# An embedding, attention and top-2 expert kernel on one core: twelve expert tiles taken from the rows of the first eleven units

## The diff under test

A second, smaller table is made before the rows of the last units are known. After unit 10 (eleven units) TensorE sums `cum` into `full_ps`; VectorE divides the counts by 128 without rounding up and makes a table of the first 12 such full tiles (`tab0`, lists written in iteration 20). SyncE loads their rows once the scatters of units 0 to 10 have landed. The table of the other 83 tiles leaves those 12 out, and its VectorE steps are spread over the first tiles (j = 1, 2, 3, 4 and 7) instead of standing ahead of the first tile.

So that the two stages can overlap, the tile buffers no longer lie in `pad_rows` and `rr`, but in a new `work` area over attention buffers. `xs` has 16 buffers instead of 12; `ysb` keeps 12. TensorE also gets matmuls on constants (`keep_busy`, 512 columns each): 6 at its start and 9 in each of the last six iterations. GpSimd's program keeps its order: all row scatters, then all result scatters.

```diff
+EARLY = 12
+EARLY_UNITS = 11
+assert EARLY <= -(-(EARLY_UNITS * W * TOP - E * (P - 1)) // P)
...
-        R = 12
+        R = 16
+        Y = 12
         XT = 4
...
+        work = sb("work", [P, 21 * W])
+        def in_work(at, size):
+            return work[:, at:at + size]
+        qk = in_work(0, 4 * W).rearrange("p (b q w) -> p b q w", b=2, q=2)
...
+        xs = in_work(0, R * ROW).rearrange("p (a d) -> p a d", a=R)
...
@@ SyncE
+            def early_rows():
+                for b in range(BUFS):
+                    sp.wait_ge(rows_out[b], 16 * TOP * U * ((EARLY_UNITS - 1 - b) // BUFS + 1))
+                sp.wait_ge(sc_made, UNITS)
+                sp.wait_ge(v_ready, UNITS)
...
-            row = first_row(0)
+            def load_rows(j, row):
+                if j >= R:
+                    y_landed(sp, j - R)
+                sp.dma_start(xs[:, j % R, :], xs_dram[bass.ds(row, P), :]).then_inc(loaded[j % R], 16)
+            sp.wait_ge(early_ready, 2)
+            early_rows()
+            for j in range(EARLY):
+                load_rows(j, first_row(j))
+            sp.wait_ge(tab_ready, 2)
+            row = first_row(EARLY)
             rows_complete()
-            for j in range(TILES):
+            for j in range(EARLY, TILES):
+                load_rows(j, row)
...
@@ VectorE
+            def early(ins):
+                k0[0] += 1
+                ins.then_inc(early_step, 1)
+                dve.wait_ge(early_step, k0[0])
+            def full_tiles():
+                dve.wait_ge(rk_made, EARLY_UNITS + 1)
+                early(V.tensor_copy(full_i[:], full_ps))
+            def early_ends():
+                early(V.tensor_scalar(full_i[:], full_i[:], P.bit_length() - 1, None, ALU.logical_shift_right))
+                early(V.tensor_copy(fullf[:], full_i[:]))
+                early(V.tensor_tensor_scan(full_end[:], onesf[:], fullf[:], 0.0, ALU.mult, ALU.add))
+                early(V.tensor_scalar(passed[:, 0, :], full_end[:], tileno[:, 0:1], None, ALU.is_le))
+                early(V.tensor_tensor(passed[:, 1, :], passed[:, 0, :], fullf[:], ALU.mult))
+                early(V.tensor_reduce(tab0[:], passed[:], AXX, ALU.add))
...
+            def early_lists():
+                dve.wait_ge(early_made, 1)
+                V.tensor_copy(tab_e[:, 2:EARLY + 2], tab_ps[0:1, 0:EARLY]).then_inc(early_ready, 1)
+                V.tensor_copy(tab_b[:, 0:EARLY], tab_ps[0:1, P:P + EARLY]).then_inc(early_ready, 1)
...
+                if t - 6 == EARLY_UNITS + 2:
+                    early_tiles()
...
+                    if t - 6 == EARLY_UNITS:
+                        full_tiles()
+                    if t - 6 == EARLY_UNITS + 1:
+                        early_ends()
...
+                if t == UNITS + 4:
+                    early_lists()
...
-            dve.wait_ge(tab_ready, 2)
+            dve.wait_ge(early_ready, 2)
...
             for j in range(TILES + 3):
                 if j + 1 < TILES:
                     copy_weights(j + 1, e[j + 1])
+                if j + 2 == EARLY:
+                    dve.wait_ge(tab_ready, 2)
...
                     gate(j - 1)
+                if j == 1:
+                    late_ends()
+                if j == 2:
+                    late_passed()
+                if j == 3:
+                    late_sums()
+                if j == 4:
+                    late_tiles()
+                if j == 7:
+                    late_lists()
                 if 0 <= j - 3 < TILES:
                     add_bias(j - 3, e[j - 3])
@@ TensorE
+            LATE_AT = 6
+            def keep_busy(into, count):
+                for _ in range(count):
+                    M(into.rearrange("p (a l) -> p a l", l=P), ones_bf[:], ones_bf[:, None, :].broadcast_to([P, 4, P]),
+                      start=True, stop=True)
...
+                if u == EARLY_UNITS:
+                    for k in range(TOP):
+                        for s in range(U):
+                            M(full_ps, ones_bf[:], cum[:, k, s, :], start=(k + s == 0), stop=(k + s == 2))
...
             for t in range(UNITS + LAST):
+                if t > UNITS:
+                    keep_busy(bank[6] if t == UNITS + 1 else bank[3], 4)
                 if on(3):
                     out_project(t - 3)
                 if on(1):
                     project(t - 1)
                     project_v(t - 1)
+                if t > UNITS:
+                    keep_busy(bank[6] if t == UNITS + 1 else bank[3], 3)
                 if on(2):
                     attend(t - 2)
                 if on(5):
                     ranks(t - 5)
+                if t == UNITS + 3:
+                    early_table()
                 if on(4):
                     trans2(t - 4)
+                if t > UNITS:
+                    keep_busy(bank[6] if t == UNITS + 1 else bank[3], 2)
...
+                if j == 0:
+                    pe.wait_ge(tab_step, 1)
+                if j == 1:
+                    pe.wait_ge(slotp_ready, UNITS)
+                if j == LATE_AT:
+                    pe.wait_ge(tab_ready, 2)
...
                     down(j - 1, expert_of(j - 1))
+                if j == LATE_AT:
+                    late_table()
```

More of the change, by code:

```diff
@@ L153, in build @@
         tab = sb("tab", [P, 4])
+        tab0 = sb("tab0", [P, 2])
+        full_i = sb("full_i", [P, E], I32)
+        fullf = sb("fullf", [P, E])
+        full_end = sb("full_end", [P, E])
+        taken = sb("taken", [P, E])
+        taken_step = sb("taken_step", [P, E])
+        late_row = sb("late_row", [P, 1])
+        late_end = sb("late_end", [P, E])
+        late_n = sb("late_n", [P, E])
         tile_row = sb("tile_row", [P, 1])
@@ L166, in build @@
         tab_b = sb("tab_b", [1, TILES], I32)
-        R = 12
+        R = 16
+        Y = 12
         XT = 4
[L171 to L185, removed]
+        work = sb("work", [P, 21 * W])
+        def in_work(at, size):
+            return work[:, at:at + size]
+        qk = in_work(0, 4 * W).rearrange("p (b q w) -> p b q w", b=2, q=2)
+        qz = in_work(4 * W, 2 * W).rearrange("p (s q l) -> p s q l", s=U, q=2)
+        exp_qk = in_work(6 * W, 2 * W).rearrange("p (q w) -> p q w", q=2)
+        lamv = in_work(8 * W, W)
+        xnT = in_work(9 * W, W)
+        sm = in_work(10 * W, 8 * W).rearrange("p (g q s l) -> p g q s l", g=4, q=2, s=U)
+        vx = in_work(18 * W, 3 * W).rearrange("p (b s a q f) -> p b s a q f", b=2, s=U, a=4, q=3)
+        xs = in_work(0, R * ROW).rearrange("p (a d) -> p a d", a=R)
+        xT = in_work(R * ROW, XT * P).rearrange("p (a d) -> p a d", a=XT)
+        sg = in_work(R * ROW + XT * P, 2 * FF).rearrange("p (a d) -> p a d", a=2)
+        hh = in_work(R * ROW + XT * P + 2 * FF, 2 * FF).rearrange("p (a d) -> p a d", a=2)
+        ysb = in_work(R * ROW + XT * P + 4 * FF, Y * D).rearrange("p (a d) -> p a d", a=Y)
         CB = 4
@@ L207, in build @@
         cnt_ps = bank[6][:, 0:E]
-        tab_ps = bank[5]
+        tab_ps = bank[6][:, P:3 * P]
+        full_ps = bank[7][:, 3 * P:3 * P + E]
         g_ps = [bank[0][:, 0:FF], bank[1][:, 0:FF]]
@@ L298, in build @@
         tab_ready = sem("tab_ready")
+        early_step = sem("early_step")
+        early_made = sem("early_made")
+        early_ready = sem("early_ready")
         pads_out = sem("pads_out")
@@ L301, in build @@
         pads_made = sem("pads_made")
-        xs_in = [sem(f"xs_in{r}") for r in range(R)]
+        loaded = [sem(f"loaded{r}") for r in range(R)]
         w_copied = sem("w_copied")
@@ L314, in build @@
         y_out = [sem(f"y_out{r}") for r in range(R)]
-        y_in = [sem(f"y_in{c}") for c in range(SEQS // CB)]
         sum1_ready = sem("sum1_ready")
@@ L318, in build @@
         stored = sem("stored")
-        TAB_STEPS = 14
+        TAB_STEPS = 16
+        EARLY_STEPS = 12
         CONST_IDENT = 7
@@ L331, in uses, with y_landed @@
             return (TILES - 1 - r) // R + 1
+        def y_landed(eng, j):
+            eng.wait_ge(y_out[j % R], 16 * (j // R + 1))
         def seqs(u):
@@ L385, in _ @@
             for c in range(SEQS // CB):
-                sp.dma_start(ya[:, c * CB:(c + 1) * CB, :], y_t[:, 0, c * CB:(c + 1) * CB, :]).then_inc(y_in[c], 16)
+                sp.dma_start(ya[:, c * CB:(c + 1) * CB, :], y_t[:, 0, c * CB:(c + 1) * CB, :]).then_inc(loaded[c], 16)
             for c in range(1, SEQS // CB, 2):
@@ L542, in decays @@
                 act.wait_ge(lamT_made, 1)
-                A(lamv[:].rearrange("p (s d) -> p s d", s=U), lamT_ps[:, None, :].broadcast_to([P, U, P]), ACT.Copy)\
+                A(lamv.rearrange("p (s d) -> p s d", s=U), lamT_ps[:, None, :].broadcast_to([P, U, P]), ACT.Copy)\
                     .then_inc(lamv_ready, 1)
@@ L571, in evac_xnT @@
                     act.wait_ge(v_made, u)
-                A(xnT[:], xnT_ps, ACT.Copy).then_inc(xnT_ready, 1)
+                A(xnT, xnT_ps, ACT.Copy).then_inc(xnT_ready, 1)
             def exps(u):
@@ L578, in exps @@
```

(90 more changed lines are left out.)

18 lines of the change are left out of this document (3 added, 15 removed).

## The program it belongs to

```python
h = _L0_tok_ref(x, L0_tok_W, L0_tok_b)                      # gather, + b, * sqrt(128)
h = h + _L0_attn_ref(_layernorm(h), ...)                    # 8 heads, causal, decayed, normalised output
h = h + _L0_ffn_ref(_layernorm(h), ...)

# _L0_ffn_ref
probs = softmax(x @ Wgate + bgate)                          # 32 experts
router_w, sel = top_k(probs, 2)
h = silu(x @ Wg_e + bg_e) * (x @ Wu_e + bu_e)               # for each expert e
acc = acc + w_e[:, None] * (h @ Wd_e + bd_e)                # w_e: router weight, 0 where e was not chosen
```

## The kernel as it stood

| | us |
|---|---|
| median of 3 runs | 328.0 (327.64 to 328.59) |
| the profiled execution's own time | 326.67 |
| its span in the trace | 324.9 |

### Profiler output for the unedited kernel

One profiled execution on the slowest core, in us unless ns is written; L12 is line 12 of the kernel. 1 busy time (PEld: TensorE's weight loads), 2 busy tenths in 40 slices (PEclk: granted clock), 3 DMA queues, 4 the chain that ended last, 5 costly groups with the idle time before them and its releaser, 6 DMA issues.

```text
span 324.9 us, 9635 instructions
## 1 busy us (share of the span) xinstructions
PE 265.1 (82%) x2855; PEld 227.2 (70%) x2855; DVE 273.5 (84%) x932; ACT 215.1 (66%) x671; POOL 199.4 (61%) x230
## 2 busy tenths in 40 slices
PE   3579999999999999541399999999999999998000
PEld 1346777666676776330299999999999999998000
DVE  7488999999999999863089999999988999997084
ACT  2547888888888876530177878778787787877000
POOL 6877786566555566877036766667677676676300
PEclk9999999999999999855599999999999999999655
DMA  3666766655555111226333333233332333320399
GB/s 87 224 238 208 238 246 212 199 189 189 196 181 179 52 56 61 86 74 248 105 76 94 96 85 80 54 81 101 93 84 68 91 86 79 79 48 3 85 385 304
DMA packets 33922, 43.37 MB, mean 133 GB/s; under 512 B 6545, under 2 KB 27298, under 8 KB 31952
## 3 DMA queue, kind: packets, MB, share of 16 engines
q10 hardware_dynamic: 5712, 18.09, 15.9%
q1 hardware_dynamic: 21872, 11.89, 14.3%
q0 software_dynamic: 6288, 12.78, 12.3%
HBM read 27.87 MB, written 14.78 MB: 131 GB/s over the span
## 4 chain that ended last, share of the span: by engine, by line
PE 34%; DVE 29%; issue 16%; POOL 12%; DMA 6%; ACT 1%; ACTq 0%; POOLq 0%; SPq 0%; DVEq 0%
POOL expert_rows L495 9%; PE sc_all L1328 7%; PE sc_all L1332 7%; PE bank L1342 7%; DVE sm L851 4%; DVE st L808 3%; POOL dispatched_rows L454 2%; DVE qk L822 2%; DVE aog L871 2%; DMA wgu_sb<-expert_rows 2%; PE bank L1312 2%; DVE h L886 2%; PE bank L1165 2%; DVE mi L916 1%; DVE oT L860 1%
## 5 line engine op out<-in xcount | busy, mean ns | idle before, releaser
L495 POOL DMA_INDIRECT expert_rows<-rr,pad_rows x95 | 93.8, 987 | 55.6 <-issue 40.2
L454 POOL DMA_INDIRECT dispatched_rows<-rr,slot x64 | 64.0, 1000 | 37.5 <-DVE slot L957 22.4
L1086 DVE SCALAR_TENSOR_TENSOR pad_rows<-sc_all,wcur,pad_rows 128x128 f32<-128x128 f32 x190 | 58.4, 346 | 19.1 <-PE sc_all L1332 17.5
L687 ACT ACTIVATE pad_rows<-sc_all,wcur 128x128 f32<-128x128 f32 x190 | 59.6, 364 | 2.9 <-PE sc_all L1328 0.9
L1328 PE MATMUL sc_all<-pad_rows,wcur 128*128 128x128 f32 x380 | 58.6, 277 | 0.0
L1332 PE MATMUL sc_all<-pad_rows,wcur 128*128 128x128 f32 x380 | 58.4, 277 | 0.0
L1342 PE MATMUL bank<-wd_sb,pad_rows 128*128 x380 | 58.0, 275 | 0.2 <-DVE pad_rows L1086 0.2
L1077 DVE COPY wcur<-wgu_sb 128x516 f32 x95 | 53.6, 564 | 2.5 <-issue 2.2
L695 ACT ACTIVATE rr<-bank,pad_rows 128x128 f32<-128x128 f32 x95 | 34.9, 368 | 25.6 <-PE bank L1342 25.6
L1328 PEld LDWEIGHTS sc_all<-pad_rows,wcur 128*128 128x128 f32 x380 | 50.7, 194 | 0.0
L1332 PEld LDWEIGHTS sc_all<-pad_rows,wcur 128*128 128x128 f32 x380 | 50.5, 193 | 0.0
(11 more groups left out here) (175 smaller groups left out, 483.5 us busy)
## 6 DMA issues: line engine op xcount, KB each, us to landing
wgu_sb<-wgu ACTq DMA_DIRECT2D x8, 1032.0 KB
pad_rows<-dispatched_rows SPq DMA_DIRECT2D x95, 65.0 KB, 1.9
wd_sb<-wd ACTq DMA_DIRECT2D x4, 1024.0 KB
rr<-rr SPq DMA_DIRECT2D x16, 128.0 KB, 2.2
bd_sb<-bd ACTq DMA_DIRECT2D x2, 1024.0 KB, 5.1
wgu_sb<-expert_rows SPq DMA_DIRECT2D x8, 256.0 KB, 6.9
wgu_sb<-expert_rows ACTq DMA_DIRECT2D x8, 256.0 KB, 7.6
expert_rows<-rr,pad_rows POOLq DMA_INDIRECT x95, 2.3
```

Source lines behind the costliest of these rows:

```text
L454: pool.indirect_dma_start(xs_dram, bass.IndirectOffsetOnAxis(ap=slot[:, u % BUFS, k, s:s + 1], axis=0), rr[:, u % BUFS, k, s, :], None).th ...
L495: pool.indirect_dma_start(y_dram, bass.IndirectOffsetOnAxis(ap=xs[:, r, D + 1:D + 2].bitcast(U32), axis=0), ysb[:, r, :], None, bounds_che ...
L687: nc.scalar.activation(sg[:, r, q * P:(q + 1) * P], g_ps[r][:, q * P:(q + 1) * P], ACT.Silu, bias=wcur[:, j % WB, 2 * FF + q:2 * FF + q + ...
L1086: V.scalar_tensor_tensor(out=hh[:, r, q * P:(q + 1) * P], in0=u_ps[r][:, q * P:(q + 1) * P], scalar=wcur[:, j % WB, 2 * FF + 2 + q:2 * FF ...
```

## Forecast, written ahead of the run

TensorE was taken to set the pace at 1.455 us a tile, VectorE close behind. An earlier start of 13.3 us, less 4 for table steps, plus 0.7 for the first tiles, gave 10 us: 318 us, range 313.5 to 322.

## Measured

The kernel now needs 2.2% less time.

The changed kernel takes 320.77 us (median of 4, 319.95 to 321.26) against 327.84 us for the kernel before: a ratio of 0.9782, 95% interval 0.9768 to 0.9797, so 7.1 us faster. The forecast was 318 us with a range of 313.5 to 322.

What follows compares the result with a forecast made beforehand.

Steps and rivals of the forecast that it cites:

- the earlier start: Between the stages: first tile no longer waits for the table and last rows; its gate matmul 13.3 us earlier.
- the first gate matmul at 147.3 us: Start of the tiles: first gate matmul could run about 2 us after the counts reach VectorE at 145.10.
- the early table's steps: Before the first tile: twelve dependent VectorE steps in nearly full iterations, estimated 0.2 us each, give back 2 us.
- the term for the constant matmuls: Constant matmuls on TensorE: cost under 1 us and may return as much by a faster clock.
- Table steps among the first tiles: After the start: some ten more VectorE steps, with 4% to spare, at 0.2 us each, give back 2 us.
- tiles that no longer start at half clock: First tiles: no slow first tiles any more, a gain of 0.7 us.
- The join: After twelve tiles lasting 17.5 us, near 165: late rows are loaded by then, so it costs nothing.
- catch up at 1.29 us a scatter: Tile stage: GpSimd starts results late, but its 1.29 us a tile against 1.455 lets it catch up.
- done with its row scatters near 155: Start of the tiles: GpSimd starts its result scatters only behind its row scatters, near 155.
- the forecast 10 us: Whole kernel: total gain from earlier start, table steps and no slow first tiles, 13.3 - 4 + 0.7 = 10 us.

## Review

### Why the prediction held in sign and range, and what was mis-sized

**The main cause.** The change made the kernel 7.1 us faster (327.84 to 320.77 us) because the first expert tiles no longer wait for the last rows: the first gate matmul is at 152.06 instead of 160.58 us, and five tiles have begun by 160.58. With only this overlap undone, the early loads made to wait for all row scatters and everything else kept, the kernel took 331.79 us: the overlap is worth 11.0 us, the clock lost in that wait included, and without it the change loses 4.2 us against the kernel before (327.62 us in the same series). The forecast had said so, and priced the earlier start at 13.3 us before costs.

**Where the start should have been.** The forecast put the first gate matmul at 147.3 us, plus 2 us for the early table's steps: 149.3. It was at 152.06. With only the 18 constant matmuls of the last two iterations taken out it was at 147.46, earlier than forecast. The forecast had 2 us for the early table's steps and nothing for the six constants at the start, which return 1.5 us; what the steps cost by themselves no run shows. With all constants taken out of the tail it was at 149.57; that this is the forecast number is chance, as the last iterations ran at half clock in that run, which the forecast had not assumed.

**The step that failed** was the term for the constant matmuls, "under 1 us and may return as much by a faster clock". It treated 60 matmuls as one small item, and they are three, of different sign and each above that size:
- The 18 of the last two iterations cost 4.3 us by the medians, 3.0 us by the ratios: without them the kernel took 316.49 us, with one of four executions at 319.45. In those iterations TensorE has nothing left but the counts, so there is no wait to fill, and the matmuls stand in front of the counts. In the profile of the changed kernel TensorE shows 4.48 us of matmuls on `ones_bf` from 145.31 (these 18 and two more), and VectorE idles 3.73 us for the counts behind them; GpSimd idles 3.0 us for the region ends, which need the counts as well. The Trainium skill, on the page "PSUM — Partial Sum Buffer", section "Engine vs sequencer instructions", says that matmuls start and complete in program order; this trace agrees, since `totals` had its inputs by 145.3 and ran at 149.6.
- The 36 of iterations 17 to 20 return 3.1 us by the medians, 2.1 us by ratios whose intervals just touch: 319.61 us without any in the tail, 316.49 us with these. In the profiles of these two runs, without them TensorE was busy for 6.0 of 12 us from 134 to 146, the granted clock was 0.50, which is the 1.2 GHz level, and it was still 0.60 on average from 150 to 155. With them it was busy for 9.5 of the 12 us and the clock stayed at 1.00. Of the 4.0 us between the two spans, 2.1 were gone when the counts were there, 1.0 went in the tiles and 0.9 at the end. They do not hold the clock in every execution: in the profile of the changed kernel itself it was 0.81 on average from 134 to 140 and 0.90 from 140 to 146. The Trainium skill, page "TensorE: Matmul & The Clock Gate", section "What's actually happening", names the same two levels, the lower after idleness and the upper after sustained work; the windows of these two runs agree, while the fall in the changed kernel's own profile came behind waits of at most 1.55 us.
- The six at the start return 1.5 us: 322.23 us without them, and the kernel before with nothing but these six took 326.01 us against 327.5 us. The forecast gave them no term of their own.

By the medians they come to a gain of about 0.3 us together (3.1 + 1.5 - 4.3), so the forecast that they cancel came near for the sum and was wrong for every part, which is luck. What it missed is that the changed kernel carried 3 to 4.3 us of loss that could simply be left out.

**Table steps among the first tiles.** Forecast: 2 us, less 0.7 us for tiles that no longer start at half clock. Measured: from first to last gate matmul 139.2 us against 136.8, so +2.4 where +1.3 was forecast. The first nine tiles took 16.1 us where the steady pace gives 13.0. The mechanism was right: VectorE was already busy for 96% of the steady stage, and eleven further dependent steps made the first nine tiles another 2.15 us longer, 0.2 us each, the size that had been assumed. The 3.1 us too much stand where the table steps do: from the third to the eighth tile the gates are 10.7 us apart (154.58 to 165.29) instead of 7.2, before and behind that they keep about the steady pace or a faster one. Too small was the number of steps, 13 where some ten were forecast. At 0.2 us each they make 2.6 us. For the rest the trace has single waits, TensorE 0.56 and 0.83 us for products and VectorE 0.59 and 0.75 us idle in front of the same products; what VectorE waited for there stays open.

**The join.** "Costs nothing" was right. The late rows were being loaded from 166.67 us and the first of them was transposed at 170.98, TensorE waits nowhere on a load in the tiles (the waits view from 152 us on has no such row), and it was busy for 10.00 of 10 us from 165 to 175.

**GpSimd.** It was said to catch up at 1.29 us a scatter, and for the tile stage it did; the pace stayed TensorE's 1.448 us a tile. The assumption that it would be done with its row scatters near 155 missed that the fill of the region ends waits for the counts: the last row scatter was issued at 156.17. From the last gate matmul to the last result scatter it took 5.80 us instead of 5.36, part of the 0.7 us that the end of the kernel is longer.

**The sum.** In the profiled pair: 2.8 us of start (152.06 instead of 149.3), 1.1 us in the tiles and 0.7 us at the end are missing from the forecast 10 us, which leaves 5.4. The medians gave 7.1; executions of the changed kernel spread from 319.95 to 321.26 us, and its profiled one was the slowest of the four.

### What to carry to other kernels

Work that fills a wait is free only if the wait is there: go through the engine's queue place by place and ask what useful instruction stands behind the filler, and who waits for that one. By the medians the same kind of filler gained 3.1 us where TensorE would have idled and cost 4.3 us where its next instruction was on the critical path.
When two stages are overlapped, moving small dependent steps from the gap into the new stage moves their cost too: on an engine that is 96% busy they were paid in full.
To prove an overlap, keep the whole change and put back only the wait; here that single line was worth 11.0 us.
When a term is smaller than the spread of single executions, take it from medians of several, and say how far the intervals are apart.

### What the runs showed of the hardware that was not expected

Six matmuls on constants at the start, 2.8 us long, in a wait of about 2.6 us for the first normalised rows, made a 327.5 us kernel 1.5 us faster (326.01 us). In the profile with them the first projections take 0.60 us a pair at 12.90 us, in the profile without them 1.06 us at 12.97, and the transposes of the next unit start at 15.81 instead of 17.36. The granted clock of these windows reads 1.00 in both, so here only the durations show the difference. The same six do not have the same effect in each execution: in the profile of the changed kernel the first transposes behind them took 0.44 us a pair at 11.63 us, in the run without the last 18 constants, with the same six, 0.69 us at 11.63, and its first projections still 1.06 us at 12.98. Later in the unit stage the same gate matmul stood at 103.36 in the one and, with the same six, at 105.33 in the run whose early loads wait: positions in single executions differ by more than the 1.5 us that the medians show.

The granted clock differed in the same way near the end of the unit stage. In the profile of the changed kernel it fell to 0.50 (the 1.2 GHz level) at about 137.7 us and was back at 1.00 by 141.4, though the longest waits of TensorE in the 8 us before were 0.92, 1.55 and 0.41 us. Two other runs have these matmuls too, the one without the last 18 constants and the one with eleven more VectorE steps; their TensorE shows the same three waits, 0.92, 1.55 and 0.41 us, and the clock stayed at 1.00. At the lower clock seven constant matmuls in a row took 3.17 us; the next seven, at full clock, took 1.68.
